# A two-layer gated cross-attention and expert kernel: first attention divided by its sums after the projection, mask taken into the row maxima's own matmuls, square roots on ScalarE, fewer steps in the choice of slots

**Profiler page.** How to read it: one execution, slowest core, us unless ns; L and a number is a source line. 1 busy time by engine, 2 the same in 40 slices (tenths; PEclk the granted TensorE clock), 3 DMA queues, 4 the chain that set the end, 5 groups by cost and what they waited for, 6 DMA issues and landing times.

```text
span 409.8 us, 6420 instructions
## 1 busy us (share of the span) xinstructions
PE 350.7 (86%) x1912; PEld 264.3 (64%) x1912; DVE 234.5 (57%) x728; ACT 155.7 (38%) x376; POOL 125.4 (31%) x154
## 2 busy tenths in 40 slices
PE   8879999778599999999569869999857899999950
PEld 3656555466449999998257645555546459999940
DVE  8783628795714444453578960355867415656634
ACT  4744324301005444446222435556321016656620
POOL 7184300037485232333100000000062713444440
PEclk9979999988899999999857999999977699999985
DMA  7991000001024999980910000000010126999905
GB/s 227 341 297 38 0 1 2 0 0 43 27 70 139 339 289 328 298 306 2 348 75 2 1 2 0 0 0 2 0 34 21 49 69 225 363 350 340 350 23 152
DMA packets 31861, 52.79 MB, mean 129 GB/s; under 512 B 4015, under 2 KB 23764, under 8 KB 31828
## 3 DMA queue, kind: packets, MB, share of 16 engines
q1 hardware_dynamic: 29204, 48.05, 36.4%
q0 software_dynamic: 2624, 4.34, 3.0%
HBM read 44.04 MB, written 9.51 MB: 131 GB/s over the span
## 4 chain that ended last, share of the span: by engine, by line
PE 57%; DVE 23%; DMA 10%; issue 4%; ACT 2%; POOL 2%; SPq 0%; POOLq 0%; DVEq 0%
PE ps L769 15%; PE ps L741 9%; PE ps L1074 8%; PE ps L782 8%; DMA wgt<-in_W 6%; PE ps L736 4%; DVE rcp L1140 4%; DVE mx L1561 4%; PE ps L977 2%; DVE xres L1170 2%; PE ps L1064 2%; DMA qkv<-ys 2%; PE ps L917 2%; PE ps L968 1%; PE ps L883 1%
## 5 line engine op out<-in xcount | busy, mean ns | idle before, releaser
L769 PE MATMUL ps<-xT,wgt 128*128 128x128 f32 x692 | 105.6, 276 | 2.4 <-DMA wgt<-in_W 1.5
L769 PEld LDWEIGHTS ps<-xT,wgt 128*128 128x128 f32 x692 | 90.9, 192 | 4.3 <-DMA wgt<-in_W 2.3
L516 POOL DMA_INDIRECT ys<-probs,ids x50 | 49.0, 980 | 84.5 <-DVE probs L1218 43.3
L782 PE MATMUL ps<-wgt,qkv 128*128 128x128 f32 x346 | 67.3, 277 | 0.5 <-DVE qkv L1197 0.2
L741 PE MATMUL ps<-ident 128*128 128x512 f32 (+2 forms) x132 | 58.2, 602 | 5.9 <-DVE ckv L1507 4.3
L782 PEld LDWEIGHTS ps<-wgt,qkv 128*128 128x128 f32 x346 | 52.5, 192 | 1.2 <-DVE qkv L1197 0.7
L591 ACT ACTIVATE probs<-ps 128x512 f32<-128x512 f32 x54 | 31.9, 597 | 45.7 <-PE ps L969 31.4
L741 PEld LDWEIGHTS ps<-ident 128*128 128x128 f32 x132 | 29.7, 234 | 29.2 <-issue 20.8
L1197 DVE TENSOR_TENSOR qkv<-ps,probs 128x128 f32<-128x128 f32 x92 | 26.8, 292 | 34.4 <-ACT probs L580 34.4
L506 POOL DMA_INDIRECT xs<-zx,pos x32 | 31.2, 975 | 47.4 <-DVE pos L1344 39.1
L1199 DVE SCALAR_TENSOR_TENSOR qkv<-ps,wgt,probs 128x128 f32<-128x128 f32 x81 | 28.4, 351 | 28.3 <-ACT probs L580 25.1
(11 more groups left out here) (249 smaller groups left out, 511.1 us busy)
## 6 DMA issues: line engine op xcount, KB each, us to landing
wgt<-in_W SPq DMA_DIRECT2D x23, 768.0 KB, 5.7
wgt<-in_W SPq DMA_DIRECT2D x27, 643.0 KB, 5.4
xg<-xs SPq DMA_DIRECT2D x50, 68.0 KB, 4.9
qkv<-ys SPq DMA_DIRECT2D x8, 256.0 KB, 3.8
xs<-fill SPq DMA_DIRECT2D x1, 1836.0 KB, 21.0
xs<-fill SPq DMA_DIRECT2D x1, 1564.0 KB, 14.9
ys<-probs,ids POOLq DMA_INDIRECT x50, 4.7
xres<-in_x SPq DMA_DIRECT2D x2, 256.0 KB, 3.6
```

The source lines that it names most:

```text
L516: pool.indirect_dma_start(ys[layer][:, :], bass.IndirectOffsetOnAxis(ap=ids[:, g % RY:g % RY + 1], axis=0), yrow(g), None, bounds_check=2 ...
L769: last = pe.matmul(ps[:, s % 4, k * SW:k * SW + L.width_of(job)], w[:, (k * blocks + j) * P:(k * blocks + j + 1) * P], tokens, start=True, ...
L782: last = pe.matmul(ps[:, 4 + job % 2, h * P:(h + 1) * P], hid[:, s % 4, h * P:(h + 1) * P], w, start=(j == 0 and h == 0), stop=(j == block ...
```

**Starting point.**

| | before |
|---|---|
| time, median of 3 runs | 411.79 us |
| profiled execution, time | 411.92 us |
| profiled execution, span | 409.8 us |
| PE (TensorE matmul) busy | 350.7 us, 86% |
| PEld (TensorE weight load) busy | 264.3 us, 64% |
| DVE (VectorE) busy | 234.5 us, 57% |
| ACT (ScalarE) busy | 155.7 us, 38% |
| POOL (GpSimd) busy | 125.4 us, 31% |
| chain that ended last | PE 57%; DVE 23%; DMA 10%; issue 4%; ACT 2%; POOL 2% |
| L1140 `reciprocal` in `divide_by_sums` | x8, 26.9 us, 3359 ns each |
| L741 `idle` matmuls | x132, 58.2 us |
| L437 `power` on GpSimd | x6, 6.2 us, 1028 ns each |

**Task.**

```python
x = x + tanh(g_xattn[0]) * L0_xattn(ctx, layernorm(x), mask)   # 2 heads of 64
x = x + tanh(g_ffn[0])   * L0_ffn(layernorm(x))                # 8 experts, 2 per token, silu
x = x + tanh(g_xattn[1]) * L1_xattn(layernorm(x), ctx)         # 16 heads of 8
x = x + tanh(g_ffn[1])   * L1_ffn(layernorm(x))                # shared + 12 experts, 2 per token, gelu

# L0_xattn(x, latents, mask): 512 queries, 512 + 154 keys in each batch
qn = rmsnorm(q, qn_g) * SCALE
kn = rmsnorm(k, kn_g)
attn = where(full_mask, qn @ kn.T, -max)       # the mask is on the 154 context keys
attn = softmax(attn)                           # exp(attn - row maximum) / sum
return (attn @ v) @ Wo.T + bo

# each ffn
logits = x @ Wr
top_vals, top_idx = top_k(logits, 2)           # ties go to the lower index
```

**Modification.** It does four things.

1. The first attention's values are copied undivided, with one row of sums each, by ScalarE from PSUM to SBUF (`keep`). TensorE projects each head by itself with 65 rows and 129 columns, where the last column carries the sum (`project_heads`). VectorE divides while it adds to the residual (`add_heads`), each head and tile with its own column of factors. The order of the work around it changes: the projection of the first half is called at unit 14 in place of 17, the router at 20 in place of 21, and head 0 of the second half is projected at unit 19, before the attention ends.
2. The mask's row goes into the row maxima's own matmuls as a 65th row; a fourth matmul with one row is dropped. The high part of the queries now lies with a row of ones.
3. Of GpSimd's six powers, three become a square root on ScalarE and a reciprocal on VectorE, with loads of ScalarE's function tables placed by hand (`table`).
4. `slots` has fewer dependent steps: the running sums start from a zero and so need no subtraction, and independent steps stand between dependent ones.

```diff
...
-            power(8, rstd[:, TB:T], half[:, 0:TB])
...
-            power(9, rstd[:, 0:TB], half[:, 0:TB])
-            power(10, rstd[:, TB:T], half[:, 0:TB])
...
+            def table(k, function):
+                act.activation(first[:, k:k + 1], one[:, :], function)
...
+            def keep(b, h):
+                act.wait_ge(pv_done, (11, 11, 17, 22)[2 * b + h])
+                copy(attended0[:, h, b * COLS:(b + 1) * COLS], ps[0:HD0 + 1, 4 + 2 * b + h, :]).then_inc(kept0, 1)
...
-                          5: lambda: shift(1), 10: lambda: shift(2), 14: lambda: shift(3),
-                          TURN0 + 2: lambda: turned_tokens(1, 0, OWN[0], 0)})
-            turned_tokens(1, 1, OWN[1], 0)
+                          5: lambda: shift(1), 10: lambda: shift(2), 12: lambda: keep(0, 0), 13: lambda: keep(0, 1),
+                          14: lambda: shift(3), 18: lambda: keep(1, 0),
+                          TURN0 + 2: lambda: turned_tokens(1, 0, OWN[0][0], 0)})
+            keep(1, 1)
+            table(1, ACT.Sqrt)
+            root(8, rstd[:, TB:T])
+            table(2, ACT.Silu)
+            turned_tokens(1, 1, OWN[0][1], 0)
             ffn(0, range(LAYERS[0].total + 2), LAYERS[0].tile_units)
+            table(3, ACT.Sqrt)
...
-            for m in range(2):
-                turned_tokens(2, m, m)
+            root(9, rstd[:, 0:TB])
+            turned_tokens(2, 0, 0)
+            root(10, rstd[:, TB:T])
+            table(4, ACT.Exp)
+            turned_tokens(2, 1, 1)
...
-                q = q_one[0:64, h, b * COLS + t * P:b * COLS + (t + 1) * P]
+                q = q_two[0:65, h, b * COLS + t * P:b * COLS + (t + 1) * P]
...
-                pe.matmul(con[:, 0:CK], ones_row[:, :], mask_row[:, b, 0:CK], start=False, stop=True,
...
+            def project_heads(m, heads, count):
+                pe.wait_ge(kept0, count)
+                pe.wait_ge(vec_in, 48)
+                if m == 0:
+                    pe.wait_ge(mx_used, 16)
+                else:
+                    pe.wait_ge(res_ready, 1)
+                for h in heads:
+                    for t in range(TB):
+                        c = TB * h + t
+                        at = c % 3 * (D + 1)
+                        last = pe.matmul(ps[:, PROJECTED[c // 3], at:at + D + 1],
+                                         attended0[:, h, m * COLS + t * P:m * COLS + (t + 1) * P], wo0[:, h, :],
+                                         start=True, stop=True)
+                last.then_inc(o_psum0, 1)
...
-                    PROJECT0: lambda: project_out(0, 0, woT), TURN0: lambda: turn_attended(0, 0),
+                    PROJECT0: lambda: project_heads(0, range(H0), 2),
+                    TURN0: then(lambda: turn_attended(0, 0), lambda: project_heads(1, (0,), 3)),
                     ROUTE0: lambda: route(0, 0, wr0[:, :], E0)})
             ranks(0, 0, E0)
-            idle(6, 2, 2)
-            project_out(0, 1, woT)
-            idle(9, 2, 2)
+            project_heads(1, (1,), 4)
+            idle(9, 0, 2)
             turn_attended(0, 1)
             route(0, 1, wr0[:, :], E0)
-            idle(6, 2, 2)
+            idle(6, 0, 2)
             ranks(0, 1, E0)
...
+            def add_heads(m, heads, count):
+                dve.wait_ge(o_psum0, count)
...
+                    do(dve.reciprocal(share[:, a:z], sums.rearrange("p c o -> p (c o)")), k == combos[-1] // 3)
+                part = share[:, combos[0]:combos[-1] + 1]
+                do(dve.tensor_scalar(part, part, tg[:, 0:1], None, ALU.mult))
+                for c in combos:
+                    h, t = divmod(c, TB)
...
+                    last = dve.scalar_tensor_tensor(out=xres[:, TB * m + t, :], in0=ps[:, PROJECTED[c // 3], at:at + D],
+                                                    scalar=share[:, c:c + 1], in1=xres[:, TB * m + t, :],
+                                                    op0=ALU.mult, op1=ALU.add)
...
+            def attended0_routed(count):
+                add_heads(0, range(H0), 1)
+                variance(range(0, TB))
+                scale_tokens(range(0, TB), count)
+                add_heads(1, (0,), 2)
+                logits(0, 0, E0)
+                choose(0, 0, E0)
+                slots(0, 0, E0)
+                add_heads(1, (1,), 3)
+                variance(range(TB, T))
+                scale_tokens(range(TB, T), count + 1, False)
+                logits(0, 1, E0)
+                choose(0, 1, E0)
+                slots(0, 1, E0)
+                name_tiles(0, E0)
...
                 if m == 0:
-                    do(dve.tensor_tensor(shift, upto[:, 0:experts], early, ALU.subtract))
...
                 else:
-                    do(dve.tensor_tensor(late, late, early, ALU.subtract))
...
-                    do(dve.tensor_tensor(further, upto[:, experts:2 * experts], late, ALU.subtract))
...
-                    do(dve.tensor_tensor(further, further, shift, ALU.subtract), False)
```

More of the change, by code:

```diff
@@ L125, in flamingo @@
         cols = sb("cols", [P, 6])
-        first = sb("first", [P, 1])
+        first = sb("first", [P, 5])
         gain = sb("gain", [P, 1])
@@ L204, in flamingo @@
             sem(n) for n in ("staged", "cstaged", "turn_psum", "cturn_psum"))
-        high_ready, low_ready, twin_ready = sem("high_ready"), sem("low_ready"), sem("twin_ready")
+        high_ready, low_ready, twin_ready, row_of_ones = (
+            sem(n) for n in ("high_ready", "low_ready", "twin_ready", "row_of_ones"))
         chigh_ready, clow_ready, ctwin_ready, cmask_ready = (
@@ L606, in root @@
                 act.activation(x, x, ACT.Sqrt, scale=scale).then_inc(rstd_ready, 1)
+            def table(k, function):
+                act.activation(first[:, k:k + 1], one[:, :], function)
             act.wait_ge(const_ready, 1)
-            act.activation(first[:, :], one[:, :], ACT.Sqrt)
+            table(0, ACT.Sqrt)
             act.wait_ge(rows_ready, 1)
@@ L801, in ranks @@
                 pe.wait_ge(const_ready, 5)
-                pe.wait_ge(oT_ready, 4 * layer + 3)
+                if layer == 0:
+                    pe.wait_ge(kept0, 3)
+                else:
+                    pe.wait_ge(oT_ready, 3)
                 n, at = (TB + 1) * experts, HALF * m
@@ L845, in attend, with project_out @@
                     values(u, probs[:, u % 4, :]).then_inc(pv_done, 1)
-            def project_out(layer, m, w):
-                pe.wait_ge(oT_ready, 4 * layer + 2 * m + 2)
+            def project_heads(m, heads, count):
[3 more added lines that the diff above has]
+                    pe.wait_ge(mx_used, 16)
+                else:
+                    pe.wait_ge(res_ready, 1)
[7 more added lines that the diff above has]
+                last.then_inc(o_psum0, 1)
+            def project_out(m, w):
+                pe.wait_ge(oT_ready, 2 * m + 2)
                 for t in range(TB * m, TB * m + TB):
-                    last = pe.matmul(ps[:, OWN[m], t % TB * P:(t % TB + 1) * P], oT[:, t * P:(t + 1) * P], w,
+                    last = pe.matmul(ps[:, OWN[1][m], t % TB * P:(t % TB + 1) * P], oT[:, t * P:(t + 1) * P], w,
                                      start=True, stop=True)
@@ L855, in turn_attended @@
                 pe.wait_ge(res_ready, 2 * layer + m + 1)
-                turn_tokens(2 * layer + 1, m, OWN[m])
+                turn_tokens(2 * layer + 1, m, OWN[layer][m])
             def route(layer, m, w, experts):
@@ L860, in route @@
                 for t in range(TB * m, TB * m + TB):
-                    last = pe.matmul(ps[:, OWN[m], t * 16:t * 16 + experts], zT[:, t * P:(t + 1) * P], w,
+                    last = pe.matmul(ps[:, OWN[layer][m], t * 16:t * 16 + experts], zT[:, t * P:(t + 1) * P], w,
                                      start=True, stop=True)
@@ L1117, in variance, with scale_tokens @@
                 dve.tensor_scalar(rstd[:, part], var, a, c, ALU.mult, ALU.add).then_inc(var_ready, 1)
-            def scale_tokens(tiles, count):
+            def scale_tokens(tiles, count, inverse=True):
                 dve.wait_ge(rstd_ready, count)
+                if not inverse:
+                    part = rstd[:, tiles[0]:tiles[-1] + 1]
+                    do(dve.reciprocal(part, part))
                 for t in tiles:
@@ L1131, in add_bias, with divide_by_sums @@
                                             op0=ALU.mult, op1=ALU.add))
-            def divide_by_sums(layer, b, i):
-                dve.wait_ge(pv_done, ((11, 11, 17, 22)[2 * b + i], 22 + 20 * b + 10 * (i + 1))[layer])
+            def add_heads(m, heads, count):
+                dve.wait_ge(o_psum0, count)
+                n = D + 1
+                share = small[:, 11, 0:H0 * TB]
+                combos = range(TB * heads[0], TB * heads[-1] + TB)
+                for k in range(combos[0] // 3, combos[-1] // 3 + 1):
+                    a, z = max(3 * k, combos[0]), min(3 * k + 3, combos[-1] + 1)
```

(97 more changed lines are left out.)

79 lines of the change are left out of this document (33 added, 46 removed).

**Outcome.** Change in run time: -3.0%.

The kernel after took 399.21 us (median; 398.53 to 399.62) against 411.79 us before. The ratio is 0.970, with a 95% interval of 0.965 to 0.974: some 12.4 us less. The profiled execution took 399.62 us, with a span of 397.7 us.

What follows compares the result with a forecast made beforehand. TensorE was taken to set the first attention's pace up to 64 us, then VectorE to the last slot positions at 107.8 us. Gains of 9.4 + 1.2 + 1.0 + 0.9 = 12.5 us, less 1 us, gave 400.3 us, range 396.5 to 404.5.

Steps and rivals of the forecast that it cites:

- The divisions: First attention, VectorE: four reciprocals of 3.37 us and their multiplications of 0.69 us each leave the path, 16.2 us.
- the adds: First attention, VectorE: adds per head and tile come onto the path, 4 us more than the two adds before.
- the projection: First attention, TensorE: sixteen tiles with half the rows in place of four tiles, some 2.4 us more.
- TensorE's held-up router: First half's router: TensorE, in order and still busy with attention units, holds it up, 3.5 us added.
- The mask's matmul: First attention's twelve row maxima: the mask's matmul, 0.26 us each, leaves the path, 3.1 us.
- The table load: Start of the expert tiles: the 1.28 us load behind the first tile's tokens moves ahead of them, saving 1.2 us.
- The roots: Between the layers: two powers of 1.01 us become a root and a reciprocal, 0.5 us less each.
- The slots: Second layer's slots: four steps are lost, 0.9 us less.
- What was kept back: Whole kernel: 1 us of the summed gain held back for waits that fall badly.

**Why the prediction was right, and where it was not.**

The measured 399.2 us lies 1.1 us below the predicted 400.3 us. The largest cause was named rightly. Two terms, 4.3 us of the predicted 12.5 us, brought some 0.5 us, and the terms that made up for them were partly too small and partly luck, so that the number came out this close is luck.

**The divisions: right, somewhat over-sized.** The main cause of the gain is that VectorE no longer takes the reciprocals of the first attention's sums, 64x512 each, four times 3.37 us, with four multiplications of 0.69 us. Between the last row maximum and the first half's slot positions the changed kernel is 5.6 us faster, of some 12 us in all; no other stage gives more than 2.3 us. It is the largest part and less than half. The prediction let 16.2 us leave the path and 9.9 us come back (the adds 4, the projection 2.4, TensorE's held-up router 3.5), 6.3 us net. With the division alone in the kernel before, that time fell from 27.15 to 21.83 us, 5.3 us, and the kernel took 408.0 us, 0.9% less. Up to the second half's positions it was 3.9 us; but that last stretch took 15.1 to 17.3 us with the same code, so the 1.4 us lost in it is not clear of the executions' differences.

**Why 16.2 us of divisions bring only 5.** TensorE's queue became the limit. In the changed kernel VectorE waits 3.92 us for the first projection and 2.62 us for the next, and TensorE sits in order behind the units of the attention. The prediction had this as a held-up router, and the sign and rough size were right.

**The mask's matmul: wrong.** The prediction let the mask's matmul, 0.26 us in each of twelve row maxima, 3.1 us, leave the path. At the last row maximum the changed kernel had won 0.1 us (64.52 against 64.62 us). The step that failed is that only the matmul was costed, and not what has to be written for its replacement. The unit did become shorter, and by more than was said: 0.55 us, 2.34 to 1.79 us. But GpSimd's write of the row of ones, 1.80 us, held VectorE's scaling of the context rows (2.48 us in place of 1.05 us), TensorE waited 3.16 us, the projections ran in 4.11 us in place of 2.60 us, and the attention began 3.6 us late. With the write moved to ScalarE, and nothing else changed, the attention began at 29.67 us in place of 33.61 us, the last row maximum came at 60.63 us, and the kernel took 397.2 us. With the mask alone in the kernel before, the attention began at 33.20 us with GpSimd's write and at 29.70 us with ScalarE's, and the last row maximum came at 64.2 and 60.6 us: the write is worth 3.5 us, and some 0.4 us more of the changed kernel's late start is not explained by it.

**The table load: wrong.** The prediction took 1.2 us for the load of 1.28 us that stands behind the first tile's tokens. The step that failed is the overlap: TensorE runs eight matmuls, 1.13 us, in the same time, and the silu needs the first of them before it can start. From the first tile's tokens to the third's it is 4.89 us in all four traces with the load there and 4.5 us in the four without it, 0.4 us less.

**The roots: right, and under-sized.** The two between the layers got 1.0 us and brought some 1.4 us, in every trace that has them. The third, in the second half of the first layer, was put at nothing and let the router start some 0.4 us earlier. With roots and tables alone in the kernel before, the kernel took 408.9 us, 1.0% less (0.7 to 1.3%), against 2.2 us in the prediction. The rows explain some 2 us of these 4 us; the rest stays open.

**The slots: right for the second layer, left out for the first.** From the first step behind the ranks to the second half's positions VectorE takes 3.31 us before and 2.55 us after in the second layer, 0.8 us where 0.9 us was predicted. In the first layer the same steps went from 3.07 to 2.33 us, and those of the first half from 1.85 to 1.55 us: 1.0 us that the prediction did not have.

**What was kept back, 1 us, wasn't needed, and the rest is luck.** The last stage was 1.9 us shorter with nothing changed in it: its idle matmuls took 12.70 us in place of 13.85 us, in a stretch where the granted clock was 0.95 in place of 0.87. In the other traces this stage took 91.2 to 92.7 us. The stretch of the first layer's tiles was 1.2 us shorter, of which at most 0.4 us is the table and most of the rest two waits for weights fewer; it differs by 1.5 us between two executions of the changed kernel. These some 3 us are the executions' own differences, and they stand in for the mask and the table.

**What to carry to other kernels.**

When a wide reciprocal of sums stands on the path, carry the sums through the next matmul as one more column and divide by a narrow column while adding: here two reciprocals of 3.37 us became three of 0.30 us together, with 2.29 us of adds in place of two multiplications of 0.69 us and one add of 0.75 us. Expect the saving to be cut down by the engine that had been hidden behind it, 16.2 us to 5.3 us here, and look at its queue's order first. A set-up write that a change needs is part of its cost even if it lies 15 us ahead of its reader: read what the engine beside it does at that moment, and put the write on an engine that is idle there. Before a row of the chain is counted as a saving, look at what the other engines do under it: the table load of 1.28 us covered 1.13 us of matmuls, and moving it away brought 0.4 us. And when stages of unchanged code differ by 1 to 3 us between executions, compare from one fixed event to the next in all traces rather than whole stages.

**What the runs showed of the hardware.**

- A GpSimd write of 2,048 elements in one partition held a VectorE instruction of 128x96 elements for its whole length: 1.95 us in place of 0.3 us. ScalarE's write of the same row took 1.91 us, and the scaling behind it started no later than in the kernel before.
- A wait of TensorE can cost more than itself: after the 3.16 us wait the projections took 4.11 us in place of 2.60 us. Behind waits of 2.34 and 2.05 us (in the kernels with the division alone and with the mask alone) the router took 1.87 and 1.88 us, with the granted clock down to 0.50; in the others, behind waits of at most 1.86 us, it took 1.06 us. The two levels are 1.2 and 2.4 GHz.
- A score matmul with 64 rows behind 128-row ones stood on the chain with 0.42 us, with 65 rows 0.23 us, both at a granted clock of 1.00. That more rows were faster was not expected.
